# A four-layer megakernel in which TensorE multiplies the identity while it waits at the seams between stages

## The chip, the cores and the metric

The kernel runs on the 8 cores of one Trainium2 chip. Each core takes one of two sequences and one block of 128 of its 512 tokens for the output; the cores don't talk to each other. The metric is the device time in microseconds (us) of the slowest core. Engines: PE is TensorE (PEld its weight loads), DVE VectorE, ACT ScalarE, POOL GpSimd, SP the engine that issues the DMAs. PSUM has eight banks of 128 partitions x 2 KB.

## The reference

Four layers over x of 2 x 512 tokens x 256 features, each with a residual and a layer norm:

```python
x = _layernorm(x + _L0_attn_ref(x, w_qkv, w_o))       # 16 heads of 16, causal softmax
x = _layernorm(x + _L0_ffn_ref(x, ...))               # 16 heads of 128 with rotary positions, then 4 experts, top 2
x = _layernorm(x + _L1_attn_ref(x, ...))              # state space layer: norm, in_proj, conv of 4 taps, silu,
                                                      #   scan over 16 states, gate, out_proj
x = _layernorm(x + _L1_ffn_ref(x, Wr, Wg, Wu, Wd))    # 8 experts, top 2: silu(x Wg) * (x Wu), Wd
```

In the state space layer:

```python
def step(h, inp):
    dt_t, B_t, C_t, u_t = inp
    dA = jnp.exp(dt_t[..., None] * A)
    h = dA * h + (dt_t * u_t)[..., None] * B_t[:, None, :]
    return h, jnp.sum(h * C_t[:, None, :], axis=-1) + D_param * u_t
```

## The kernel before

The program is five blocks, one after the other, written out by hand for each engine. I call them stage A (attention with small heads), B (attention with rotary heads), M (4 experts), C (the state space layer) and D (8 experts). A block ends for every engine with a branch and a barrier over all five; the waits at it show in the profile as waits for PEq or POOLq at the block's line (L268 from A to B, L596 from B to M, L1007 from M to C, L1249 from C to D). Within a block the order on an engine is the order of its code, and semaphores order the engines among themselves. Stages A, B and M compute all 512 tokens (four tiles of 128, `NT = 4`); the end of C and all of D compute the core's own 128.

A seam looks alike each time. The last projection of a stage ends in PSUM. DVE adds the residual (`pre`), takes the statistics (L133, L135) and a variance (L120 or L128), POOL raises it to -1/2 (L155, L160), DVE scales (L146), PE turns the tokens with `transpose_tokens` (L173, eight transposes of 128x128 against `ident`), ACT and DVE evacuate them to `xT`, `xh` and `xl` (L179 to L196), and the barrier follows. The first PE work of the next stage is: in B the projections of queries and keys (`project`, L635 to L637, fp32 split into a high and a low part) which DVE rotates (L846, L850); in M the router (L1019, 16 matmuls of 4 columns), then the up projections (L1031 to L1033); in C the transposes themselves and the input projection (L1272 to L1274); in D the router (L1636) and the up projections (L1646). At the seam from M to C the scaling and shifting of tokens (L146, L1103, L1165) lies ahead of the barrier and the transposes behind it.

Stage C goes on as follows. DVE makes diagonal matrices of the taps (`c_dtap`, L1472) after `c_loaded`, a semaphore that counts eight DMAs issued at the start of the stage, `c_wout` the last; then it convolves three of the four channel tiles, and PE convolves the fourth (L1281). SiLU on ACT, and PE's projection to B, C and the step (L1288) follow. PE spreads B with the selector `sel` (L1313, 128x512 bf16) and C (L1340). In the loop over the 16 states ACT makes decays (L1431), DVE scans (L1531, L1540), POOL multiplies by C (L1596), and PE makes inputs (L1332) and sums over the states (`c_sum`, L1355). Behind the loop come the gate on DVE (L1551, L1555), the output projection (L1360), a norm, two transposes (L1365), and stage D.

Of the kernel before, what the change touches and what calls it, by code (L numbers as in the profile page):

```python
# [17 lines left out]
P = 128  # L18
# [3 lines left out]
NT = S // P  # L22
# [17 lines left out]
NS = 16  # L40
# [24 lines left out]
def build_program(nc, a, out):  # L65
    top = ExitStack()
    with top:
# [5 lines left out]
        def sem(name):  # L73
            if name not in sems:
                sems[name] = top.enter_context(nc.semaphore(name))
            return sems[name]
# [81 lines left out]
        def pool_rstd_twice(pool, n, tiles):  # L158
            pool.wait_ge(sem("var_twice"), 2 * n)
            pool.tensor_tensor(twice[:, :, tiles], twice[:, :, tiles], power[:, :, tiles],  # L160
                               ALU.pow).then_inc(sem("rstd_ready"), 1)


        def transpose_tokens(pe, src, src_ready, done, first_ready=None):
# [54 lines left out]
        with lay:  # L219
# [48 lines left out]
            with nc.Block() as blk:  # L268
# [23 lines left out]
                def _(pe):  # L292
# [108 lines left out]
                    for t in range(NT):  # L401
# [3 lines left out]
                        ins.then_inc(sem("a_oproj"), 1)  # L405
                    pe.wait_ge(sem("a_pre"), NT)
                    transpose_tokens(pe, nrm, sem("a_nrm"), sem("a_turn2"))

                @blk.scalar
# [161 lines left out]
        with lay:  # L571
# [24 lines left out]
            with nc.Block() as blk:  # L596
# [22 lines left out]
                def _(pe):  # L619
# [130 lines left out]
                    for t in range(NT - 1):  # L750
                        out_project(t, range(EARLY, B_H)).then_inc(sem("b_oproj"), 1)
                    out_project(NT - 1, range(4, B_H)).then_inc(sem("b_oproj"), 1)
                    pe.wait_ge(sem("b_h"), NT)
                    transpose_tokens(pe, nrm, sem("b_nrm"), sem("b_turn2"))

                @blk.scalar
# [239 lines left out]
        with lay:  # L996
# [10 lines left out]
            with nc.Block() as blk:  # L1007
# [6 lines left out]
                def _(pe):  # L1014
# [49 lines left out]
                    for e in range(2, MOE_B):  # L1064
                        ups(e)
                        downs(e - 1)
                    downs(MOE_B - 1)

                @blk.scalar
# [123 lines left out]
        with lay:  # L1193
# [55 lines left out]
            with nc.Block() as blk:  # L1249
# [13 lines left out]
                def _(pe):  # L1263
                    transpose_tokens(pe, nrm, sem("c_nrm"), sem("c_turn"), sem("m_kept"))


                    pe.wait_ge(sem("c_win_lo"), KD)
                    pe.wait_ge(sem("x_lo"), 6)
                    for m in range(KI):
# [5 lines left out]
                        ins.then_inc(sem("c_in"), 1)  # L1275

                    pe.wait_ge(sem("c_dtap"), TAPS)
                    pe.wait_ge(sem("c_zero"), 1)
# [6 lines left out]

                    for n, m in enumerate((0, 1, KI - 1, 2)):
                        pe.wait_ge(sem("c_xc"), n + 1)
                        ins = pe.matmul(bank[0][0:ROWS, :], wx[:, m, :], xc[:, m, :], start=(n == 0), stop=(n == KI - 1))  # L1288
# [32 lines left out]
                    def drive(r):  # L1321
# [12 lines left out]
                        ins.then_inc(sem("c_driven"), 1)  # L1334

                    pe.wait_ge(sem("c_split"), 1)
                    spread_b(0)
# [7 lines left out]
                    for n in range(NS + 2):  # L1345
                        if n < NS:
                            drive(2 * n)
                            if n == 0:
                                spread_b(1)
                            drive(2 * n + 1)  # L1350
                            if n + 2 < NS:
                                spread_b(n + 2)
                        if n >= 2:
                            pe.wait_ge(sem("c_hc"), n - 1)
                            pe.matmul(yacc[:, :], ident[:, :], hc[n % 2][:, :, :].rearrange("p m s -> p (m s)"),  # L1355
                                      start=(n == 2), stop=(n == NS + 1)).then_inc(sem("c_sum"), 1)

                    pe.wait_ge(sem("c_y"), 1)
                    for kt in range(KI):
                        ins = pe.matmul(bank[1][:, 0:D], gz[:, kt * P:(kt + 1) * P], wout[:, kt, :],  # L1360
                                        start=(kt == 0), stop=(kt == KI - 1))
                    ins.then_inc(sem("c_oproj"), 1)
                    pe.wait_ge(sem("c_res"), 1)
                    for kt in range(KD):
                        ins = pe.transpose(bank[2][:, kt * P:(kt + 1) * P], res[:, NT - 1, kt * P:(kt + 1) * P], ident[:, :])  # L1365
                    ins.then_inc(sem("c_turn2"), 1)

                @blk.scalar
# [460 lines left out]
```

## Time and profile before

| | us |
|---|---|
| three runs | 534.76, 537.63, 557.30 |
| median | 537.63 |
| the profiled execution | 535.34 |
| its span, core 0 (the slowest) | 533.4 |
| spans of the other cores | 521.5 to 530.8 |
| core 0: first matmul of A, B, M, C, D | 8.0, 114.7, 334.5, 376.8, 503.6 |

The span of a core is from its first to its last instruction. The profile gives for each stretch the clock that the chip granted to TensorE, as a share of 2.4 GHz: 1.00 is 2.4 GHz, 0.50 is 1.2 GHz, and what lies between is a stretch with some of each. Matmuls overlap: the length of a single one holds its latency, the distance of two starts is what one costs in a series. A wait in square brackets is the idle time of the engine just before the instruction, and who ended it.

### The profile page before, as it was taken

Reading aid. Unit: us, or ns where it says so; the run is one execution under the profiler, and the core shown is the slowest. Engines: PE = TensorE matmul, PEld = TensorE weight load, DVE = VectorE, ACT = ScalarE, POOL = GpSimd, SP = SyncE. Lnnn points to the kernel's source line nnn. Section 1 sums busy time; section 2 is a strip of 40 time slices with the busy share of each in tenths; the row PEclk is TensorE's granted clock in tenths of the full one; section 3 lists DMA queues with packets and bytes.
Section 4 is the critical chain, followed back from the end, with each engine's and each line's share of the span. In section 5 each row is a group of like instructions: output and inputs, shape, how many; then the busy total and the mean of one; then the engine's idle time right before and its main releaser. Section 6 shows DMA issues by size and latency. Waiting matters only on the chain. (4 is left out here: it accounts for less than half of the span.)

```text
span 533.4 us, 7747 instructions; the slowest of 8 cores (521.5 to 533.4 us)
## 1 busy us (share of the span) xinstructions
PE 431.8 (81%) x2544; PEld 317.9 (60%) x2544; DVE 354.8 (67%) x793; ACT 283.1 (53%) x690; POOL 209.8 (39%) x172
## 2 busy tenths in 40 slices
PE   3999998758889989889898997996575377776596
PEld 1565665636677767677677885785423365553354
DVE  0566566466969889898895305677466788886421
ACT  1657658213555666656655421323237799997221
POOL 1000000308676667765773001225000879896000
PEclk9989889978989999999998998589588589999599
DMA  7700000021431111021000000400495000000000
GB/s 188 209 2 2 1 2 1 1 59 62 116 103 60 32 49 41 21 79 41 1 1 2 1 1 0 159 0 2 108 300 202 0 2 0 2 1 0 1 0 11
DMA packets 16028, 24.81 MB, mean 47 GB/s; under 512 B 4431, under 2 KB 8531, under 8 KB 15732
## 3 DMA queue, kind: packets, MB, share of 16 engines
q1 hardware_dynamic: 15988, 24.32, 15.1%
q8 instruction: 21, 0.34, 0.3%
q14 instruction: 19, 0.16, 0.1%
HBM read 24.18 MB, written 0.13 MB: 46 GB/s over the span
## 5 line engine op out<-in xcount | busy, mean ns | idle before, releaser
L800 ACT ACTIVATE b_pr<-psum,b_nmax 128x128 f32<-128x128 f32 (+1 forms) x64 | 33.7, 527 | 55.8 <-DVE b_nmax L867 55.6
L901 POOL TENSOR_TENSOR b_qk<-b_part 128x512 f32<-128x512 f32 x32 | 43.2, 1354 | 40.1 <-DVE b_part L850 40.0
L1332 PEld LDWEIGHTS psum<-c_diag,c_duT 128*128 128x128 f32 x256 | 32.3, 204 | 31.0 <-ACT c_diag L1414 24.8
L1332 PE MATMUL psum<-c_diag,c_duT 128*128 128x128 f32 x256 | 35.2, 293 | 19.0 <-ACT c_diag L1414 13.6
L867 DVE TENSOR_REDUCE b_nmax<-psum 128x1 f32<-128x128 f32 (+1 forms) x64 | 31.3, 490 | 27.7 <-PE psum L666 26.5
L850 DVE SCALAR_TENSOR_TENSOR b_part<-psum,b_bqk,b_rope 64x512 f32<-64x512 f32 x64 | 48.0, 750 | 2.1
L875 DVE TENSOR_SCALAR b_pr<-b_pr,b_rsum 128x128 f32<-128x128 f32 (+1 forms) x64 | 47.7, 746 | 2.3
L909 POOL TENSOR_TENSOR b_qk_l<-b_qk,b_qk_h 128x512 fp32r<-128x512 f32 x32 | 41.1, 1297 | 15.4 <-ACT b_qk_h L785 11.8
L1588 POOL TENSOR_TENSOR c_dbu<-c_du,c_bs 128x512 f32<-128x512 f32 x32 | 40.3, 1279 | 7.1 <-ACT c_bs L1406 6.4
L635 PE MATMUL psum<-xh,b_wqk_h 128*128 128x512 f32 x64 | 29.0, 453 | 15.9 <-DVE b_part L850 11.4
L518 DVE TENSOR_REDUCE a_nmax<-psum 128x2 f32<-128x256 f32 (+3 forms) x32 | 26.3, 822 | 21.4 <-PE psum L345 21.0
L558 POOL TENSOR_TENSOR b_wqk_l<-b_wqk,b_wqk_h 128x512 fp32r<-128x512 f32 x2 | 2.5, 1264 | 96.3 <-ACT b_wqk_h L469 96.3
L458 ACT ACTIVATE a_pr<-psum,a_nmax 128x128 f32<-128x128 f32 (+3 forms) x64 | 33.1, 524 | 5.9 <-DVE a_nmax L518 5.4
L704 PE MATMUL psum<-b_wo,b_attT 128*128 128x256 f32 x128 | 30.7, 390 | 2.2 <-ACT b_attT L778 2.2
L354 PE MATMUL psum<-ident,a_pr 128*128 128x128 f32 x160 | 26.3, 299 | 4.6 <-DVE a_prT L525 4.5
L674 PE MATMUL psum<-ident,b_pr 128*128 128x128 f32 x160 | 28.6, 277 | 0.0
L663 PE MATMUL psum<-b_qk_h 128*128 128x128 f32 (+1 forms) x64 | 26.0, 407 | 2.9 <-POOL b_qk_l L909 2.9
L846 DVE SCALAR_TENSOR_TENSOR b_part<-psum,b_bqk,b_rope 128x512 f32<-128x512 f32 x32 | 23.8, 743 | 5.3 <-PE psum L637 5.0
L704 PEld LDWEIGHTS psum<-b_wo,b_attT 128*128 128x128 f32 x128 | 24.0, 195 | 5.2 <-issue 2.3
L637 PE MATMUL psum<-xl,b_wqk_h 128*128 128x512 f32 x64 | 26.4, 412 | 0.0
L636 PE MATMUL psum<-xh,b_wqk_l 128*128 128x512 f32 x64 | 26.3, 410 | 0.0
L155 POOL TENSOR_TENSOR rstd<-var_eps,power 128x2 f32<-128x2 f32 (+1 forms) x4 | 2.6, 651 | 59.8 <-DVE var_eps L120 59.8
(265 smaller groups left out, 1244.8 us busy)
## 6 DMA issues: line engine op xcount, KB each, us to landing
b_wqk<-in_b_wqk SPq DMA_DIRECT2D x16, 256.0 KB, 3.0
d_up<-in_d_wup SPq DMA_DIRECT2D x8, 512.0 KB, 11.6
b_wv<-in_b_wv SPq DMA_DIRECT2D x8, 256.0 KB, 2.7
b_wo<-in_b_wo SPq DMA_DIRECT2D x1, 2048.0 KB, 11.4
d_dn<-in_d_wdn SPq DMA_DIRECT2D x8, 256.0 KB, 11.7
a_wqkv<-in_a_wqkv SPq DMA_DIRECT2D x4, 384.0 KB, 6.6
b_rope<-in_b_rope SPq DMA_DIRECT2D x1, 1024.0 KB, 8.7
m_up<-in_m_wup SPq DMA_DIRECT2D x4, 256.0 KB, 3.2
```

Source lines behind the costliest of these rows:

```text
L458: act.activation(pr[s % 6][:, 0:w], sc_of(u, n)[:, 0:w], ACT.Exp, bias=nmax[:, s:s + 1], scale=1.0, accum_out=ssum[:, s:s + 1]).then_inc(s ...
L635: pe.matmul(x[:, :], wh, xh[:, kt, :], start=(kt == 0), stop=False)
L674: ins = pe.transpose(tp[s % 2][:, j * P:(j + 1) * P], pr[s % (LAG + 1)][:, j * P:(j + 1) * P], ident[:, :])
L704: ins = pe.matmul(op[t][:, 0:D], attT[:, h, t * P:(t + 1) * P], wo[:, h, :], start=(h == 0), stop=(h == B_H - 1))
L800: act.activation(pr[s % (LAG + 1)][:, 0:w], sc[s % 2][:, 0:w], ACT.Exp, bias=nmax[:, s:s + 1], scale=1.0, accum_out=ssum[:, s:s + 1]).then ...
L850: ins = v.scalar_tensor_tensor(out=t[lo:lo + half_p, 1, :], in0=xb_of(h, c)[hi:hi + half_p, :], scalar=bqk[lo:lo + half_p, c, 1, h:h + 1], ...
L867: v.tensor_reduce(nmax[:, s:s + 1], sc[s % 2][:, 0:w], AX.X, ALU.max, negate=True).then_inc(sem("b_max"), 1)
L875: v.tensor_scalar(p, p, rsum[:, s - 1:s], None, ALU.mult).then_inc(sem("b_pr"), 1)
L901: pool.tensor_tensor(qk[c][:, :], part[c][:, 0, :], part[c][:, 1, :], ALU.add).then_inc(sem("b_qk"), 1)
L909: pool.tensor_tensor(qk_l[h % 2][c][:, :], qk[c][:, :], qk_h[h % 2][c][:, :].bitcast(F32), ALU.subtract).then_inc(sem("b_qk_lo"), 1)
L1332: ins = pe.matmul(TURNED[r % 3][:, j * P:(j + 1) * P], duT[k][:, j * P:(j + 1) * P], diag[n % 2][:, j, :], start=True, stop=True)
L1588: pool.tensor_tensor(dbu[r % 4][:, :], du[:, m, :], bs[n % 2][:, :], ALU.mult).then_inc(sem("c_dbu"), 1)
```

## The change

A helper `keep_busy(pe, dst, n)` gives PE n matmuls, each with the bf16 identity as weights and the same identity, repeated four times (512 columns), as the moving matrix. They write a PSUM bank which nobody reads at that time, and signal nobody. It is called at 15 places, with 156 matmuls in all. The only new wait is one for `c_bs` at the end of the loop of stage C, since the ballast writes bank `bb` there, which ACT has to have read.

| place on PE | ballast |
|---|---|
| A, after the last sum with the residual (`a_pre`), before the transposes | 6 |
| A, after the transposes, before the barrier | 15 |
| B, after the output projection; after the transposes | 8; 12 |
| M, after the last down projection | 34 |
| C, after the transposes; after the input projection | 12; 12 |
| C, before the third and the fourth projection to B, C and step | 5; 5 |
| C, before the spread of B | 10 |
| C, before each of the last two sums of the loop | 6; 6 |
| C, before the output projection; after it; after the last transposes | 10; 11; 4 |

```diff
+        def keep_busy(pe, dst, n):
+
+            for _ in range(n):
+                pe.matmul(dst[:, :], ident_bf[:, :], ident_bf[:, :].unsqueeze(1).to_broadcast([P, NT, P]),
+                          start=True, stop=True)
...
                     pe.wait_ge(sem("a_pre"), NT)
+                    keep_busy(pe, bank[5], 6)
                     transpose_tokens(pe, nrm, sem("a_nrm"), sem("a_turn2"))
+                    keep_busy(pe, bank[5], 15)
...
                     out_project(NT - 1, range(4, B_H)).then_inc(sem("b_oproj"), 1)
+                    keep_busy(pe, bank[4], 8)
                     pe.wait_ge(sem("b_h"), NT)
                     transpose_tokens(pe, nrm, sem("b_nrm"), sem("b_turn2"))
+                    keep_busy(pe, bank[4], 12)
...
                     downs(MOE_B - 1)
+                    keep_busy(pe, bank[2], 34)
...
+                    keep_busy(pe, bank[3], 12)
                     pe.wait_ge(sem("c_win_lo"), KD)
                     pe.wait_ge(sem("x_lo"), 6)
...
+                    keep_busy(pe, bank[6], 12)
                     pe.wait_ge(sem("c_dtap"), TAPS)
...
                     for n, m in enumerate((0, 1, KI - 1, 2)):
+                        if n >= 2:
+                            keep_busy(pe, bank[6], 5)
                         pe.wait_ge(sem("c_xc"), n + 1)
...
+                    keep_busy(pe, bb, 10)
                     pe.wait_ge(sem("c_split"), 1)
...
+                        if n == NS:
+                            pe.wait_ge(sem("c_bs"), NS)
+                        if n >= NS:
+                            keep_busy(pe, bb, 6)
                         if n >= 2:
                             pe.wait_ge(sem("c_hc"), n - 1)
...
+                    keep_busy(pe, bb, 10)
                     pe.wait_ge(sem("c_y"), 1)
...
                     ins.then_inc(sem("c_oproj"), 1)
+                    keep_busy(pe, bank[3], 11)
                     pe.wait_ge(sem("c_res"), 1)
...
                     ins.then_inc(sem("c_turn2"), 1)
+                    keep_busy(pe, bank[3], 4)
```

In the order of the instructions (lines are those of the kernel that is shown; `waits` are semaphores). First PE at the seam from B to M, before the change: the output projection, the first and the last of the eight transposes (L173), the end of the block and the router (L1019).

```order
L704 MATMUL psum<-b_wo,b_attT 128x256 x20
L173 MATMUL psum<-ident,scratch 128x128 [waits b_nrm,b_h]
...
L173 MATMUL psum<-ident,scratch 128x128
L596 UNCONDITIONAL_BRANCH
L1013 UNCONDITIONAL_BRANCH [waits barrier_Pool_Activation_PE_DVE_SP_release]
L1019 MATMUL psum<-m_wr,scratch 128x4 [waits x_lo,m_small]
```

The same place after the change (L712, L179 and L1029 there, the ballast is L167):

```order
L712 MATMUL psum<-b_wo,b_attT 128x256 x20
L167 MATMUL psum<-ident_bf 128x512 x8
L179 MATMUL psum<-ident,scratch 128x128 [waits b_nrm,b_h]
...
L179 MATMUL psum<-ident,scratch 128x128
L167 MATMUL psum<-ident_bf 128x512 x12
L604 UNCONDITIONAL_BRANCH
L1023 UNCONDITIONAL_BRANCH [waits barrier_Pool_Activation_PE_DVE_SP_release]
L1029 MATMUL psum<-m_wr,scratch 128x4 [waits x_lo,m_small]
```

Nothing changes its place; eight matmuls that wait for nothing now stand ahead of the first transpose's waits, and twelve ahead of the barrier. Second, PE at the end of stage C, before the change: the last two inputs of the loop, the last three sums, the output projection, the transposes, the barrier and stage D's router.

```order
L1332 MATMUL psum<-c_diag,c_duT 128x128 [waits c_scan,c_diag]
L1332 MATMUL psum<-c_diag,c_duT 128x128 x3
L1355 MATMUL psum<-c_hc,ident 128x512 [waits c_hc] x3
L1360 MATMUL psum<-c_wout,c_gz 128x256 [waits c_y]
L1360 MATMUL psum<-c_wout,c_gz 128x256 x3
L1365 MATMUL psum<-ident,res 128x128 [waits c_res]
L1365 MATMUL psum<-ident,res 128x128
L1249 UNCONDITIONAL_BRANCH
L1631 UNCONDITIONAL_BRANCH [waits barrier_Pool_Activation_PE_DVE_SP_release]
L1636 MATMUL psum<-d_wr,scratch 128x8 [waits d_x,d_small]
```

After it:

```order
L1375 MATMUL psum<-c_hc,ident 128x512 [waits c_hc]
L167 MATMUL psum<-ident_bf 128x512 [waits c_bs]
L167 MATMUL psum<-ident_bf 128x512 x5
L1375 MATMUL psum<-c_hc,ident 128x512 [waits c_hc]
L167 MATMUL psum<-ident_bf 128x512 x6
L1375 MATMUL psum<-c_hc,ident 128x512 [waits c_hc]
L167 MATMUL psum<-ident_bf 128x512 x10
L1381 MATMUL psum<-c_wout,c_gz 128x256 [waits c_y]
L1381 MATMUL psum<-c_wout,c_gz 128x256 x3
L167 MATMUL psum<-ident_bf 128x512 x11
L1387 MATMUL psum<-ident,res 128x128 [waits c_res]
L1387 MATMUL psum<-ident,res 128x128
```

The last three sums, the output projection and the transposes, which stood in a row, now have ballast ahead of each of their waits but the first.

## Rows read from the trace of the kernel before

**Rows 1.** Spans of two cores, with the mean granted clock

```profile
core 0: 533.4 us, clock 0.906
...
core 5: 521.5 us, clock 0.923
```

**Rows 2.** The page: PE's busy time, and the granted clock in 40 slices

```profile
PE 431.8 (81%) x2544; PEld 317.9 (60%) x2544; DVE 354.8 (67%) x793; ACT 283.1 (53%) x690; POOL 209.8 (39%) x172
...
PEclk9989889978989999999998998589588589999599
```

**Rows 3.** Stretches of core 0: busy time by engine, PEclk, DMA

```profile
110.20:114.60 4.40, 0.00 (x0) 0.00 (x0) 3.81 (x8) 1.34 (x2) 0.00 (x0) 0.70 0.00 0
129.00:132.50 3.50, 3.50 (x11) 2.72 (x10) 0.92 (x4) 1.80 (x6) 3.03 (x3) 0.51 0.10 37
334.50:338.00 3.50, 3.48 (x17) 3.50 (x17) 0.00 (x0) 0.00 (x0) 0.00 (x0) 0.50 0.28 24
368.50:376.70 8.20, 0.00 (x0) 0.00 (x0) 7.08 (x21) 1.81 (x4) 2.90 (x3) 0.68 0.00 0
431.00:485.00 54.00, 40.41 (x246) 29.20 (x246) 47.20 (x162) 54.00 (x121) 49.60 (x40) 1.00 0.00 1
490.90:495.70 4.80, 2.08 (x2) 0.50 (x2) 1.81 (x5) 0.00 (x0) 0.76 (x1) 0.50 0.00 0
503.50:507.90 4.40, 4.29 (x8) 2.36 (x9) 2.50 (x18) 2.67 (x3) 0.00 (x0) 0.50 0.01 4
```

**Rows 4.** Timeline, seam A to B, core 0: start, length, instruction, [idle before]

```profile
108.15 0.67 PE L173 MATMUL psum<-ident,scratch 128*128 128x128 f32 x4 [1.87 <-DVE scratch L146]
...
114.66 0.76 PE L635 MATMUL psum<-xh,b_wqk_h 128*128 128x512 f32 x1 [4.52 <-PEq L268]
...
115.22 0.63 PE L636 MATMUL psum<-xh,b_wqk_l 128*128 128x512 f32 x1
...
115.65 0.63 PE L637 MATMUL psum<-xl,b_wqk_h 128*128 128x512 f32 x1
...
117.67 0.75 DVE L846 SCALAR_TENSOR_TENSOR b_part<-psum,b_bqk,b_rope 128x512 f32<-128x512 f32 x1 [3.48 <-PE psum L637]
...
118.95 0.39 PE L636 MATMUL psum<-xh,b_wqk_l 128*128 128x512 f32 x1
...
119.18 0.39 PE L637 MATMUL psum<-xl,b_wqk_h 128*128 128x512 f32 x1
```

**Rows 5.** Timeline at seam B to M, core 0

```profile
329.45 0.67 PE L173 MATMUL psum<-ident,scratch 128*128 128x128 f32 x4 [1.81 <-DVE scratch L146]
...
330.37 1.09 PE L173 MATMUL psum<-ident,scratch 128*128 128x128 f32 x4 [0.25 <-DVE scratch L146]
...
334.52 3.55 PE L1019 MATMUL psum<-m_wr,scratch 128*128 128x4 f32 x16 [3.07 <-PEq L596]
```

**Rows 6.** Timeline of the first part of stage C, core 0

```profile
376.80 1.94 PE L173 MATMUL psum<-ident,scratch 128*128 128x128 f32 x8 [8.35 <-PEq L1007]
...
390.89 0.87 DVE L1472 TENSOR_SCALAR c_dtap<-ident,c_cw 128x128 f32<-128x128 f32 x4 [8.59 <-DMA c_wout<-in_c_wout]
...
400.94 1.05 PE L1288 MATMUL psum<-c_xc,c_wx 128*33 128x512 f32 x2 [0.91 <-ACT c_xc L1377]
...
409.99 0.61 PE L1313 MATMUL psum<-c_bcs,c_sel 128*128 128x512 bf16 x1 [2.91 <-DVE c_bcs L1508]
```

**Rows 7.** Timeline of the end of stage C, core 0

```profile
491.71 2.08 PE L1355 MATMUL psum<-c_hc,ident 128*128 128x512 f32 x2 [1.80 <-POOL c_hc L1596]
...
495.73 3.78 PE L1360 MATMUL psum<-c_wout,c_gz 128*128 128x256 f32 x8 [1.94 <-DVE c_gz L1555]
...
501.96 0.69 PE L1365 MATMUL psum<-ident,res 128*128 128x128 f32 x2 [2.46 <-DVE res L1565]
...
503.61 0.99 PE L1636 MATMUL psum<-d_wr,scratch 128*128 128x8 f32 x4 [0.96 <-PEq L1249]
```

**Rows 8.** Timeline of core 5, the last sum of stage C

```profile
480.66 1.12 PE L1355 MATMUL psum<-c_hc,ident 128*128 128x512 f32 x2 [1.79 <-POOL c_hc L1596]
```

## What I predicted

> **What bounds the kernel now.** I read the spans of the cores first [rows 1]: the time is that of core 0, 533.4 us from first to last instruction, 12 us behind core 5, and the profiled execution took 535.34 us, so 1.9 us lie around the span. The page's slices [rows 2] come next. Under TensorE (PE) the row of the granted clock has full nines with isolated fives and eights; the fives stand at the seams: around 112 to 119 us, 330 to 344, 371 to 385, 409 to 429 and 491 to 508. Then I read single stretches of core 0 [rows 3]. From 110.2 to 114.6 PE does nothing and the clock falls (0.70 on average, that is from 2.4 to 1.2 GHz in the midst); in 368.5 to 376.7 it does nothing for 8.2 us and it falls too; from 490.9 to 507.9 everything runs at 1.2 GHz. In the long loop of stage C (431 to 485 us) PE is busy for 40.4 of 54 us and the clock stays at 1.00, so full activity isn't needed to hold it. The chain of waits doesn't reach back through a branch, so each seam was followed in the timeline.
>
> At a seam one chain runs through all engines: PE's last matmul, VectorE's (DVE's) statistics, GpSimd's (POOL's) power, DVE's scaling, PE's transposes, their evacuation, a branch with a barrier, PE's first matmul of the next stage. PE's pieces of that chain, and what follows until the clock is back, are what a full clock can shorten. A matmul of 512 columns starts every 0.43 us at 1.2 GHz (115.22 to 115.65) and every 0.23 us at 2.4 GHz (118.95 to 119.18) [rows 4].
>
> **The change part by part.** It adds 156 matmuls of 512 bf16 columns, and takes nothing away. The nearest row of the same shape is the spread of B, 0.61 us alone at 1.2 GHz [rows 6]; in a series I price each at the spacings above: 0.23 us, or 0.43 if the clock is low. One cost is a lower bound too: 512 columns at 2.4 GHz are 0.21 us. So the whole ballast is 36 us of PE time at full clock and 67 us at half. It lies on the path only where it ends later than the wait that it fills.
>
> Stage A to B. Six: 1.4 us in a wait of 1.87 us [rows 4]; the wait starts at the end of the output projection and the ballast some 0.5 us later, since it waits for DVE's last sum of the residual: +0.1. Fifteen: 3.5 us in a wait of 4.52 us, nothing [rows 4]. The gain: the first projection of stage B is six matmuls, which take 6 x 0.43 = 2.6 us now and 1.4 us at full clock; DVE waits 3.48 us for it and then works without a gap, so -1.2. The four other cold matmuls lie beside DVE: nothing.
>
> Stage B to M. Eight: 1.84 us in 1.81 us, +0.05. Twelve: 2.8 us in 3.07 us, nothing [rows 5]. Gains: the second four transposes took 1.09 us against 0.67 for the first four, of which I take 0.3. Sixteen router matmuls of 4 columns take 3.55 us at 1.2 GHz; everything in stage M hangs on their logits. At full clock they take half, 1.8 us, or, by the 0.17 us of a transpose at full clock, 2.7 us. So -0.9 to -1.8; I take -1.6, since they are bound by weight loads, which also halve. The up projections behind them run faster, but wait for the routing on DVE and ScalarE (ACT): -0.3. What PE gains there it waits for later, so a fall of the clock in the middle of stage M is as likely as before.
>
> Stage M to C. Thirty-four: 7.8 us in 8.35 us, nothing. Eight transposes in 1.94 us and the cold half of the input projection would give 0.9 and 1.8 us, but DVE's convolution starts only when the weights of the stage have landed: it sat idle for 8.59 us until the DMA of c_wout [rows 6]. The DMAs are issued at the start of the stage, 376.8 us, so 14.1 us of core 0 are fixed there whatever PE does: 0 gained. The cover is gone only if that DMA lands over 2 us sooner. Twelve before the input projection (2.8 us) and twelve behind it lie under the same DMA. Five and five between the last small projections: 1.15 us before the last, where PE waited 0.91 us for the last SiLU: +0.2. Ten before the spread of B: 2.3 us in 2.91 us, nothing.
>
> End of stage C. The last sum took 2.08 us on core 0 and 1.12 us on core 5, where the clock was still high [rows 7, 8]: -0.96. Its six ballast matmuls, 1.4 us, lie in a wait of 1.80 us. Ten: 2.3 us in 1.94 us, +0.4. The output projection, 3.78 us, halves: -1.9. Eleven: 2.5 us in 2.46 us, +0.1. Two transposes: -0.2. Four: 0.9 us in 0.96 us, +0.1.
>
> Stage D. From its first matmul to 507.9 us PE is busy 4.29 of 4.40 us at 0.50 [rows 3, 7], and it goes on without a gap to its last matmul, so half of that comes back: -2.2.
>
> Sum: gains 1.2 + 0.3 + 1.6 + 0.3 + 0.96 + 1.9 + 0.2 + 2.2 = 8.7, costs 0.1 + 0.05 + 0.2 + 0.4 + 0.1 + 0.1 = 0.95, net -7.7 us; at 0.21 us for each ballast matmul the costs are below 0.5 and the net -8.2. I take -8. Against the profiled execution that is 527.3 us, against the median of the runs (537.63 us, 2.3 us above it) 529.6 us. I say 528.
>
> One row speaks against the ballast. The clock fell during the second group of four transposes of seam B to M: the first four took 0.67 us and the second four, of the same shape, 1.09 us [rows 5]; transposes did not hold it. The Trainium skill says the same more sharply, on its page "TensorE: Matmul & The Clock Gate", Part 4: in transpose mode the clock gate doesn't count TensorE as busy. By that rule the transposes between two pieces of ballast are idle time; the third rival has its price.
>
> **The rivals.** First, slower: the ballast isn't counted as activity (an identity is nearly all zeros), and the clock falls where it fell. For it: no row of before has such a matmul in a series. Against it: the loop of stage C holds the clock with PE busy three quarters of the time [rows 3]. Then each piece that runs at 1.2 GHz outlasts its wait: fifteen, half of them cold, +0.4; twelve 5.2 in 3.07, +2.1; thirty-four, of which 13 fit before the fall, 12.0 in 8.35, +3.7; five and five +3.4; six 2.6 in 1.80, +0.8; ten 4.3 in 1.94, +2.4; eleven 4.7 in 2.46, +2.3; four 1.7 in 0.96, +0.8. That is +15.9 us: 553 us, 2.9% slower. It decides where the sum of overruns passes the gains that are left, and shows from the point at which the stretches from 369 to 377 us and from 488 to 503 us show 0.5 instead of 1.0.
>
> Second, more is won: on core 0 there are also single short stretches at 1.2 GHz which follow a seam, such as 129.0 to 132.5 us, PE busy all the time [rows 3]. Each costs up to half of 3.5 us where PE is the bound. If the earlier start of PE and the steady clock remove three of them, that is 5 us more: 523 us, 2.7% faster. For it: they come after the cold seams. Against it: PE also waits there for DVE and POOL, and the ballast does nothing about that.
>
> Third, the clock falls inside a seam all the same, since the ballast leaves it idle for a moment or because of the transposes. At B to M the gain of the router (1.6 us) would be lost and twelve matmuls would overrun by 2.1 us; with a half of that at one other seam the net is 8 - 5.5 = 2.5 us: 534 us, no change that can be told.
>
> Fourth, the ballast makes all eight cores' TensorE dense and a power limit takes the full rate down. The loop of stage C and the dense stretches on all cores show only full and half rate [rows 1, 3], so there is no row for it. If full rate fell by a fifth, each microsecond in which PE is the bound would take 0.25 us more; of the 431.8 us that PE is busy [rows 2] a fifth, 86 us, as the bound makes 21 us, and 21 - 8 = +13 us, 550 us. The Trainium skill has such a limiter on the same page, Part 1, with 13/16 of the clock once a third core of a die runs dense matmuls; no run here shows it.
>
> **How the numbers follow.** Forecast 528 us, chance 0.50, its own range 524 to 532. Second rival 0.23. Third 0.16. First 0.08. Fourth 0.03. A measurement of this kernel tells about 2% (10.8 us, that is 526.9 us) from no change. Faster by more needs a net of over 10.8 us: the second rival and a part of the forecast's upper end, 0.30. Slower by more: the first, and the fourth, 0.10. Within: 0.60. The range goes from 518 (the second rival with two more of the short stretches) to 535 us (the third), and leaves out the first and the fourth.
>
> **What would show it.** In the profile after, the granted clock is 1.0 between 107 and 125 us, 328 and 336, 369 and 380, and from 487 us to the last matmul. The first projection of stage B takes about 1.6 us to its first reader instead of 3.0; the router 1.8 instead of 3.55; the last sum 1.1; the output projection 1.9; stage D some 2 us less. DVE's wait for c_wout stays and grows by the time that PE is earlier. PE's waits after each piece of ballast are short and not negative: no reader on DVE starts later, counted from its own input, than before. I am wrong if the clock is at 0.5 where ballast runs, if the middle of stage C gets shorter (then the DMA was no cover), or if stage B or M spends more time at 1.2 GHz than before.

## The result, and the profile after

| | us |
|---|---|
| before, median of 21 runs | 535.0 |
| after, median of 21 runs | 528.07 |
| ratio of after to before | 0.9879, 95% interval 0.9864 to 0.9893 |
| profiled execution after | 529.58 |

The change saves 6.5 us, 1.2%: real, and short of the 2% from which I would call a kernel faster. The forecast was 528. Executions more than 1.5% above a kernel's fastest, in which mostly one whole die ran slower, are left out of ratios and counts. First the spans, with the mean granted clock, of three cores after:

```profile
core 0: 525.3 us, clock 0.954
...
core 2: 527.6 us, clock 0.910
...
core 7: 526.9 us, clock 0.957
```

Core 0 is 8.1 us shorter than in [rows 1], at 0.954 instead of 0.906. Core 2 is the slowest. It and core 3 show 0.910 and 0.911, where the other six cores show 0.954 to 0.970; that is taken up under "What the ballast at the seam from A to B brings", and until then I read core 0. The page, PE's busy time and the granted clock in 40 slices:

```profile
PE 465.6 (88%) x2694; PEld 336.0 (64%) x2700; DVE 350.1 (66%) x793; ACT 284.0 (54%) x690; POOL 210.0 (40%) x172
...
PEclk9899899997888888888889999979989779999999
```

The fives of [rows 2] are gone. In stage C a fall is left, the sevens (core 0 is at 0.50 from 411.8 to 425.4 us), which costs nothing that the traces show: from the end of the last projection to the last sum core 0 takes 90.9 us instead of 91.8, and the last sum alone accounts for that. The row of eights from 132 to 277 us, in stage B, is new; the page shows core 2. Core 0 in stretches, which answer to [rows 3] (seam A to B; the router and first up projections; the first down projections of stage M; seam M to C; end of C; start of D):

```profile
107.00:115.50 8.50, 6.65 (x33) 3.61 (x32) 5.21 (x13) 1.41 (x2) 1.11 (x1) 1.00 0.07 16
...
331.00:334.50 3.50, 3.29 (x20) 3.07 (x21) 1.00 (x7) 0.21 (x1) 0.00 (x0) 0.82 0.33 77
343.50:350.30 6.80, 6.08 (x26) 5.95 (x27) 5.38 (x13) 0.00 (x0) 1.37 (x1) 0.50 0.00 0
364.00:372.50 8.50, 7.53 (x36) 3.25 (x34) 7.29 (x22) 1.81 (x4) 3.13 (x4) 1.00 0.00 0
486.00:491.00 5.00, 4.67 (x18) 1.77 (x17) 2.40 (x9) 0.61 (x1) 1.26 (x1) 1.00 0.00 0
499.00:503.00 4.00, 4.00 (x11) 1.81 (x10) 3.11 (x17) 2.04 (x3) 0.00 (x0) 1.00 0.00 0
```

In four of these stretches (the seams A to B, M to C, the end of C, the start of D) the clock is at 1.00 throughout. In stage M it still falls, twice: behind the router, and at a worse place than before during the down projections of the first expert, with PE busy for 6.08 of 6.80 us. The seam from A to B in the timeline of core 0 (the ballast is L167):

```profile
106.11 1.47 PE L167 MATMUL psum<-ident_bf 128*128 128x512 bf16 x6 [0.52 <-DVE pre L550]
107.41 0.72 PE L179 MATMUL psum<-ident,scratch 128*128 128x128 f32 x4
...
109.30 3.40 PE L167 MATMUL psum<-ident_bf 128*128 128x512 bf16 x15
113.98 0.47 PE L643 MATMUL psum<-xh,b_wqk_h 128*128 128x512 f32 x1 [1.28 <-PEq L274]
...
115.72 0.75 DVE L856 SCALAR_TENSOR_TENSOR b_part<-psum,b_bqk,b_rope 128x512 f32<-128x512 f32 x1 [2.20 <-PE psum L645]
```

Both pieces end ahead of what PE waits for, and DVE waits 2.20 us for the first projection instead of 3.48 [rows 4]. The first part of stage C:

```profile
386.05 0.87 DVE L1495 TENSOR_SCALAR c_dtap<-ident,c_cw 128x128 f32<-128x128 f32 x4 [8.78 <-DMA c_wout<-in_c_wout]
...
392.30 2.02 PE L1303 MATMUL psum<-c_xc,c_wx 128*33 128x512 f32 x4
...
394.26 1.25 PE L167 MATMUL psum<-ident_bf 128*128 128x512 bf16 x5
395.41 0.63 ACT L1400 ACTIVATE c_xc<-c_conv 128x512 f32<-128x512 f32 x1 [1.61 <-DVE c_conv L1506]
395.44 1.05 PE L1303 MATMUL psum<-c_xc,c_wx 128*33 128x512 f32 x2
396.42 1.25 PE L167 MATMUL psum<-ident_bf 128*128 128x512 bf16 x5
397.60 1.05 PE L1303 MATMUL psum<-c_xc,c_wx 128*33 128x512 f32 x2
```

DVE still waits 8.8 us for the DMA, so PE's warm input projection bought nothing. But the last projection now starts at 397.60, although its input, the last SiLU, is there at 395.41 + 0.63 = 396.04; in [rows 6] it started right behind the SiLU. The end of stage C and the start of D:

```profile
488.39 1.12 PE L1375 MATMUL psum<-c_hc,ident 128*128 128x512 f32 x2 [0.33 <-POOL c_hc L1619]
489.35 2.32 PE L167 MATMUL psum<-ident_bf 128*128 128x512 bf16 x10
491.51 1.94 PE L1381 MATMUL psum<-c_wout,c_gz 128*128 128x256 f32 x8
493.28 2.54 PE L167 MATMUL psum<-ident_bf 128*128 128x512 bf16 x11
495.90 0.44 PE L1387 MATMUL psum<-ident,res 128*128 128x128 f32 x2
496.18 1.03 PE L167 MATMUL psum<-ident_bf 128*128 128x512 bf16 x4
497.65 0.58 PE L1659 MATMUL psum<-d_wr,scratch 128*128 128x8 f32 x4 [0.45 <-PEq L1260]
```

Against [rows 7] the last sum took 1.12 us instead of 2.08, the output projection 1.94 instead of 3.78.

Core 0's two spans by stretch, each from one first instruction to the next: first projection of B -1.29; evacuation at B to M -0.21; router to the second of the up projections -1.86; the rest of stage M +0.91; first transpose of C to the last projection +0.93 (the first tap came 0.58 sooner, and from there it took 1.50 longer); last sum -0.95; +0.06 ahead of the output projection; from it to the transposes -1.83; +0.10 to D; D -2.13. These make -6.3 us. The other -1.8 us (start, stages A and B) are not the change's: they vary as much from core to core, stage A (from its first matmul to the first transpose of the seam) from 95 to 101 us.

### The profile page after: what moved, and what is told of

It reads as the page before. It is cut to its first block and busy times, and to the rows that moved or that the text cites. A ratio compares the mean times of both kernels' runs of the same rounds, so it can differ in the third digit from the quotient of the medians.

```text
span 527.6 us, 8052 instructions; the slowest of 8 cores (515.3 to 527.6 us)
## 1 busy us (share of the span) xinstructions
PE 465.6 (88%) x2694; PEld 336.0 (64%) x2700; DVE 350.1 (66%) x793; ACT 284.0 (54%) x690; POOL 210.0 (40%) x172
## 5 line engine op out<-in xcount | busy, mean ns | idle before, releaser
L1347 PE MATMUL psum<-c_diag,c_duT 128*128 128x128 f32 x256 | 36.1, 298 | 18.1 <-ACT c_diag L1437 12.7
L885 DVE TENSOR_SCALAR b_pr<-b_pr,b_rsum 128x128 f32<-128x128 f32 (+1 forms) x64 | 42.4, 663 | 2.3
L167 PE MATMUL psum<-ident_bf 128*128 128x512 bf16 x156 | 36.2, 379 | 0.5 <-DVE pre L550 0.5
L643 PE MATMUL psum<-xh,b_wqk_h 128*128 128x512 f32 x64 | 30.5, 477 | 3.9 <-DVE b_part L860 2.6
L682 PE MATMUL psum<-ident,b_pr 128*128 128x128 f32 x160 | 31.2, 298 | 0.0
L712 PE MATMUL psum<-b_wo,b_attT 128*128 128x256 f32 x128 | 29.8, 382 | 1.3 <-ACT b_attT L788 1.3
L671 PE MATMUL psum<-b_qk_h 128*128 128x128 f32 (+1 forms) x64 | 27.7, 433 | 1.6 <-POOL b_qk_l L919 1.6
L360 PE MATMUL psum<-ident,a_pr 128*128 128x128 f32 x160 | 24.6, 284 | 4.4 <-DVE a_prT L533 4.3
L645 PE MATMUL psum<-xl,b_wqk_h 128*128 128x512 f32 x64 | 27.8, 434 | 0.0
L644 PE MATMUL psum<-xh,b_wqk_l 128*128 128x512 f32 x64 | 27.8, 434 | 0.0
L167 PEld LDWEIGHTS psum<-ident_bf 128*128 128x128 bf16 x156 | 14.8, 98 | 19.8 <-issue 3.7
```

The source lines that it names most:

```text
L167: pe.matmul(dst[:, :], ident_bf[:, :], ident_bf[:, :].unsqueeze(1).to_broadcast([P, NT, P]), start=True, stop=True)
L643: pe.matmul(x[:, :], wh, xh[:, kt, :], start=(kt == 0), stop=False)
L682: ins = pe.transpose(tp[s % 2][:, j * P:(j + 1) * P], pr[s % (LAG + 1)][:, j * P:(j + 1) * P], ident[:, :])
L885: v.tensor_scalar(p, p, rsum[:, s - 1:s], None, ALU.mult).then_inc(sem("b_pr"), 1)
L1347: ins = pe.matmul(TURNED[r % 3][:, j * P:(j + 1) * P], duT[k][:, j * P:(j + 1) * P], diag[n % 2][:, j, :], start=True, stop=True)
```

## The experiments

Ratios are to runs of the kernel before on the same chip. Diffs are against the changed kernel unless said otherwise; `...` marks lines left out. "The fives" are the two pieces of five matmuls between the last projections of stage C; e1, e2 and so on are the kernels of the experiments, by the numbers in their names.

### Without the two fives

```diff
                     for n, m in enumerate((0, 1, KI - 1, 2)):
-                        if n >= 2:
-                            keep_busy(pe, bank[6], 5)
```

> The changed kernel without the two pieces of five ballast matmuls between the last four projections to B, C and step; the other 146 stay. My theory: the second piece of five starts only after the third projection, which the last SiLU already overtakes, so the ten delay the last projection; from the end of PE's convolution to the end of the last projection core 0 took 1.76 us before and 3.27 us after, so this kernel is 1.5 us faster than the changed one: ratio to before 0.985 (the changed one has 0.988). Rival, my recorded price of +0.2 us: the stretch stays near 3.1 us, ratio 0.9875. Second rival: the clock falls there without ballast, and the gain of 1.5 us comes with a cold stretch that takes it back, ratio 0.988.

Measured: 0.9853 (0.982 to 0.9885). The ratio alone doesn't tell it from the changed kernel's 0.9879, but the traces do. From DVE's first tap to the end of the last projection it took 11.10 us on all eight cores before and here, and 12.60 us on all eight after: 1.50 us. The last projection on core 2:

```profile
396.32 0.63 ACT L1398 ACTIVATE c_xc<-c_conv 128x512 f32<-128x512 f32 x1 [1.61 <-DVE c_conv L1504]
...
397.00 1.05 PE L1301 MATMUL psum<-c_xc,c_wx 128*33 128x512 f32 x2 [0.91 <-ACT c_xc L1398]
```

PE waits 0.91 us for the SiLU again, as in [rows 6], and the clock is at 1.00 there without the ten. So they cost 1.5 us on this stretch. My recorded 0.2 us took one five against the wait ahead of the last projection. But after the change the first five holds the third projection back to 395.44, and the second five and the last projection queue behind it.

They also bought something, so the second rival was right in part. On cores 0, 5, 6 and 7 the clock now falls 1.0 to 1.1 us behind the last projection, for 10.2 us; after the change it fell no sooner than 10 us behind it on any core. Core 0 without the fives:

```profile
393.40:403.60 10.20, 10.20 (x37) 6.76 (x37) 7.20 (x13) 7.43 (x13) 0.00 (x0) 0.50 0.42 148
```

From the end of the last projection to the end of the last sum of the loop these four cores take 91.6 to 91.8 us, against 90.8 to 90.9 on the other four and on all eight after the change. So 0.7 to 0.9 of the 1.5 us are lost again where that fall comes. It came on three of sixteen cores in the traces of two later kernels without the fives (e5, e6).

### The change in three parts

The kernel before with only the five pieces from the last sums to stage D; only those at the seams A to B and B to M; only those from the end of stage M to the spread of B:

```diff
+                        if n >= NS:
+                            keep_busy(pe, bb, 6)
...
+                    keep_busy(pe, bb, 10)
+                    pe.wait_ge(sem("c_y"), 1)
...
+                    keep_busy(pe, bank[3], 11)
```

> The kernel before with only the five pieces at the end of stage C (6 and 6 before the last sums, 10, 11, 4). Theory by the stages of the two traces: last sum -0.95, output projection and norm up to the transposes -1.84, +0.1 to stage D, stage D -2.1 to -2.9; together -4.8 to -5.6 us, ratio 0.990. Rival: stage D's clock depends on what the whole program did before, and only a part of its 2 us comes: -3.5 us, ratio 0.9935.

Measured: 0.9924 (0.9902 to 0.9946), -4.1 us. Output projection to transposes 4.40 us on all eight cores instead of mostly 6.24, stage D 25.50 instead of 27.6 to 28.4. The theory's -4.8 lies inside the interval, its rival's -3.5 as well; the stretches decide for the theory, since stage D gave its 2.1 us and more on every core.

```diff
+                    keep_busy(pe, bank[5], 6)
                     transpose_tokens(pe, nrm, sem("a_nrm"), sem("a_turn2"))
+                    keep_busy(pe, bank[5], 15)
...
+                    keep_busy(pe, bank[4], 8)
                     pe.wait_ge(sem("b_h"), NT)
                     transpose_tokens(pe, nrm, sem("b_nrm"), sem("b_turn2"))
+                    keep_busy(pe, bank[4], 12)
```

> The kernel before with only the ballast at the seams A to B (6, 15) and B to M (8, 12). Theory: first projection of B -1.3 us, router -2.0 us, +0.3 to +0.9 given back inside stage M where the clock now falls at the downs of the first expert: -2.4 to -3.0 us, ratio 0.995. Rival: stage M gives all of it back, since its length goes by when the downs of expert 0 can start: -1.3 us, ratio 0.9975.

Measured: 0.9942 (0.9923 to 0.9961), -3.1 us: near the theory, while the rival's 0.9975 lies outside. Part of the agreement is chance: the last sums of stage C ran at full clock on all eight cores here, with no ballast near them, and on two of eight before, which is 0.95 us that the theory didn't have.

```diff
+                    keep_busy(pe, bank[2], 34)
...
+                    keep_busy(pe, bank[3], 12)
...
+                    keep_busy(pe, bank[6], 12)
...
+                        if n >= 2:
+                            keep_busy(pe, bank[6], 5)
...
+                    keep_busy(pe, bb, 10)
```

> The kernel before with only the ballast from the end of stage M to the spread of B (34, 12, 12, 5, 5, 10). Theory: the DMA of the eighth weight hides all that PE gains there (0), and the two pieces of five cost 1.5 us: 1.5 us slower than before, ratio 1.003. Rival, as recorded: 0 to +0.2 us, ratio 1.000. Second rival: the DMA is no full cover and the warm input projection brings 1 us or more, ratio 0.998 or below.

Measured: 1.0014 (0.9999 to 1.003), +0.75 us. The first tap to the last projection took 12.6 to 12.7 us again on every core, so the 1.5 us are there. What can account for the other half is the effect seen in e3: on seven of eight cores the last sums ran at full clock (5.76 us from the last input to the last sum, as with the ballast; on core 0 it was 6.71, as on six of eight cores before), although no ballast stood near them. So where the clock falls at the end of stage C seems to hang on what ran far ahead of it; how is open, and there is one trace of each kernel. The three parts add up to -0.76 - 0.58 + 0.14 = -1.20%, the whole change has -1.21%. But all three have the warm last sum, 0.95 us or 0.18% on most cores, which can be gained only once, and each interval is about 0.2% to either side, so this close a sum is partly chance. The 78 matmuls of this part, half of the ballast, brought nothing in sum.

### Is the DMA the cover?

The changed kernel without the fives and without the twelve behind the input projection; the first two of the eight DMAs signal a semaphore of their own, and DVE waits for them alone before the taps (ACT likewise before its SiLU of the channel tile that PE convolves, not shown):

```diff
+                    for dst, name in ((cw, "c_cw"), (cols, "c_cols")):
+                        sp.dma_start(dst[:], a[name]).then_inc(sem("c_first"), 16)
...
-                    v.wait_ge(sem("c_loaded"), SSM_SMALL)
+                    v.wait_ge(sem("c_first"), 32)
                     for k in range(TAPS):
...
+                    v.wait_ge(sem("c_loaded"), SSM_SMALL)
                     v.wait_ge(sem("c_bc"), 1)
```

> The changed kernel without the two fives and without the twelve behind the input projection, in which the two weights that the convolution needs (c_cw and c_cols, the first two DMAs of stage C) have a semaphore of their own, so that DVE starts on the taps without the other six. Theory: the DMA was the cover; from the first transpose of stage C to the first tap it takes 5 us instead of 9.5 to 14.1, from there DVE and PE set the pace, and the last projection ends about 17.5 us after the first transpose instead of 22.4 to 25.3: -5 to -8 us against the kernel without the fives, ratio 0.972 to 0.976. Rival: the two small DMAs land as late as the large ones, since the queues run side by side: no change, 0.985.

Measured: 0.9735 (0.9707 to 0.9763), 520 us, the lowest ratio of the study. PE and DVE on core 2:

```profile
366.65 1.07 PE L179 MATMUL psum<-ident,scratch 128*128 128x128 f32 x8 [0.99 <-PEq L1017]
...
371.30 0.87 DVE L1494 TENSOR_SCALAR c_dtap<-ident,c_cw 128x128 f32<-128x128 f32 x4
...
384.38 0.68 DVE L1515 TENSOR_TENSOR c_bc<-psum,c_live 33x512 f32<-33x512 f32 x1 [2.50 <-PE psum L1301]
```

The taps begin 4.65 us behind the first transpose, with no wait, instead of 9.5 to 14.1, and the last projection ends at +17.65 us on every core instead of +20.6 to +25.2. Then the kernel before, without ballast, with the same edit:

> The kernel before, without any ballast, with the same semaphore of its own for the first two DMAs. Theory: the cold transposes and the cold first half of the input projection now lie on the path; the last projection ends about 21 us after the first transpose (25.2 at most before): -3 to -4 us, ratio 0.993 to 0.995. The difference of this stretch to that of the changed kernel with the same semaphore, 2.5 to 4 us, is what the ballast from M to C is worth once the cover is gone. Rival: the clock doesn't matter there even so, since DVE's three convolutions set it: difference under 1 us.

Measured: 0.9892 (0.9867 to 0.9917), -5.8 us, more than the 3 to 4 us that I had expected. Its last projection ends at +19.7 to +20.0 us, not at +21. Here cold transposes count; the taps begin 5.42 us behind the first one, 0.77 us later than in e8:

```profile
372.28 1.94 PE L173 MATMUL psum<-ident,scratch 128*128 128x128 f32 x8 [8.35 <-PEq L1007]
...
377.70 0.87 DVE L1474 TENSOR_SCALAR c_dtap<-ident,c_cw 128x128 f32<-128x128 f32 x4
```

So the ballast from M to C is worth 0 under the DMA, and 19.75 - 17.65 = 2.1 us once it is out of the way; I had 0.9 + 1.8 = 2.7 us for the transposes and the cold half of the projection. One semaphore in the right place gains 1.1% alone, about as much as all 156 matmuls (1.2%), and together with all of them but the fives and the twelve 2.65%.

### What the ballast at the seam from A to B brings

Without the fives, 6 and 15 taken out as well:

```diff
-                    keep_busy(pe, bank[5], 6)
                     transpose_tokens(pe, nrm, sem("a_nrm"), sem("a_turn2"))
-                    keep_busy(pe, bank[5], 15)
```

> The changed kernel without the two fives and without the ballast at the seam from A to B (6 and 15). In the changed kernel, in the one without the fives and in the one with ballast at the first two seams alone, some pairs of cores run stage B at a granted clock of 0.8125 from about 117 us on (first to last score 180.2 to 180.6 us instead of 176.6 to 177.9); in the kernel before and in those without ballast at the seam from A to B no pair does. Theory: it is this seam's ballast that brings it, dense work on all cores at the start of stage B. Then no core shows a mean clock more than 0.035 below the highest of its run, the first projection takes 11.58 us again instead of 10.29 (+1.3 us), and up to 3 us of stage B come back on a pair that had it: ratio 0.983 to 0.988. Rival: the pairs come by chance or by another piece; they stay, and the ratio is 0.9853 + 0.0024 = 0.988.

Measured: 0.987 (0.9847 to 0.9893), no pair in any of six runs, and the first score 11.58 us behind the first projection again. Stage B after, cores 0 and 2 (columns as in [rows 3]):

```profile
core 0: us, PE busy (x) PEld busy (x) DVE busy (x) ACT busy (x) POOL busy (x), PEclk, DMA share, GB/s
120.00:270.00 150.00, 134.45 (x757) 105.77 (x756) 133.69 (x241) 90.22 (x234) 105.65 (x84) 0.98 0.17 50
...
core 2: us, PE busy (x) PEld busy (x) DVE busy (x) ACT busy (x) POOL busy (x), PEclk, DMA share, GB/s
120.00:270.00 150.00, 145.79 (x731) 116.05 (x730) 123.06 (x234) 88.04 (x226) 103.17 (x82) 0.81 0.18 51
```

and core 2 without the seam's ballast:

```profile
120.00:270.00 150.00, 134.34 (x763) 106.37 (x762) 130.40 (x238) 88.77 (x230) 104.46 (x83) 0.98 0.16 51
```

At 0.81 PE is busy 11 us longer in the same 150 us and does less; over the traces with this ballast, the stretch from first to last score takes 180.2 to 180.8 us on the cores at 0.81 and 176.6 to 178.1 on the others, some 3 us. In counts, over all kernels, by the mean clock of each core: a pair of neighbouring cores more than 0.035 below the highest clock of its run is in 36 of 48 executions with ballast at this seam, and in 2 of 74 without it. So the ballast makes the lower level common; why it comes on pairs, and why in some executions alone, the runs don't show. This ballast gains 1.3 us on every core and costs 3 us on a pair or more; taking it out changed no ratio that I could measure. The same on the fastest kernel:

> The kernel with the semaphore of its own for the first two DMAs of stage C, without the fives, without the twelve behind the input projection, and without the ballast at the seam from A to B. Against the same kernel with that ballast (0.9735): the first projection of B loses 1.3 us, and the pairs of cores at 0.8125 in stage B, which were slowest in several of its runs, are gone (3 us on those): ratio 0.971 to 0.976, with no core more than 0.035 below the highest clock of its run. Rival: the dense rest brings the pairs by itself, ratio 0.976 to 0.979.

Measured: 0.9748 (0.9719 to 0.9778), no pair in five runs. With the ballast it was 0.9735: the same.

### Ballast in stage M

Without the fives, with 256-column ballast in the second biases:

```diff
+                        keep_short(pe, down[3][:, D:], 5)
                         pe.wait_ge(sem("m_combT"), 1)
                         for t in range(NT):
...
+                            if t < NT - 1:
+                                keep_short(pe, down[3][:, D:], 2)
```

> The changed kernel without the two fives, with 11 ballast matmuls of 256 columns in stage M: five while PE waits for ACT's m_combT, and two behind each of the first three tiles of the second biases, into a part of the bank of the last down tile that nobody reads. Theory: the clock falls at the first down projections since the four transposes and eight matmuls of four rows ahead of them count for little, and 3.4 or 6.8 us at half clock there lie on the path; with ballast the downs of expert 0 run at 1.0 and the time from the first up projection to the last down goes from 29.4 to about 27.7 us: -1.7 us, ratio 0.982. Rival: DVE is the bound there (it works without a gap from the routing to the first downs), so the clock is held and the stage takes the same 29.4 us. Second rival: the clock falls all the same.

Measured: 0.9849 (0.9823 to 0.9875), as without it. The clock fell all the same, on six cores for 6.8 us instead of mostly 3.4, with PE busy throughout, and nearly so ahead of the fall as well. Core 0 in the two stretches:

```profile
335.10:341.90 6.80, 6.67 (x34) 4.02 (x33) 6.73 (x8) 4.84 (x9) 5.75 (x4) 1.00 0.11 45
...
341.90:348.70 6.80, 6.80 (x28) 6.06 (x29) 4.40 (x11) 0.00 (x0) 0.49 (x1) 0.50 0.00 0
```

On six cores the stage from the second up projection to the start of the last down took 31.7 us, 2.3 more than the 29.4 of most cores without it; on cores 1 and 3, where the earlier fall came 2 us behind the router's first matmul and no second one followed, 28.7 and 28.5. My theory was wrong: 11 matmuls among four thin transposes and eight matmuls of four rows did not hold the clock. A second try, on the kernel of e11, put dense work behind the router:

```diff
                     ins.then_inc(sem("m_logits"), 1)
+                    keep_busy(pe, bank[3], 6)
```

> The kernel e11 with six ballast matmuls of 512 columns (1.4 us) behind the router of stage M, ahead of the up projections. In the traces the clock falls 2 to 3 us behind the router's sixteen matmuls of four columns, during dense up projections. Theory: the fall answers to the router's thin stretch, which the six can't fill any more; the ups start 1.4 us later, the fall stays or moves, and stage M gets 0 to 1.4 us longer: ratio 0 to 0.003 above e11. Rival: six dense matmuls there keep the clock, the first fall (3.4 us at half clock, 1.7 us of PE time) is gone, and with it the second one at the downs: stage M 1 to 1.7 us shorter, ratio 0.002 to 0.003 below e11.

Measured: 0.9757 (0.9722 to 0.9792), against 0.9748 of e11. In e11 seven of eight cores fall 1.5 to 3.1 us behind the router's first matmul, and all eight once more at the first downs, six of them for 6.8 us. Here five cores have the early fall, and the later one lasts 6.8 us on one core only and 3.4 us on six. Router to last down took 32.0 us in the mean of the cores instead of 32.6, with 1.4 us of ballast in it. That is neither prediction, and no gain that a run can show. What sets the falls inside stage M stays open.

### Do transposes hold the clock?

The ballast replaced in all 15 places:

```diff
-            for _ in range(n):
-                pe.matmul(dst[:, :], ident_bf[:, :], ident_bf[:, :].unsqueeze(1).to_broadcast([P, NT, P]),
-                          start=True, stop=True)
+            for _ in range(2 * n):
+                pe.transpose(dst[:, 0:P], ident[:, :], ident[:, :])
```

> The changed kernel with another ballast: in each of the 15 places two transposes of 128 x 128 in fp32 against the identity for each matmul of 512 columns (312 instead of 156), which occupy about the same time at full clock (four took 0.67 us before). Theory, from the clock that fell during the second four transposes at the seam from B to M: transposes don't hold the clock, so it is at 0.5 in the first projection of B (11.58 us to the first score), in the router (4.4 us) and from the last sum to stage D (6.2 us for output projection and norm), and the ballast that ends cold delays the chain in places: ratio 1.000 to 1.015. Rival: any busy PE counts, and it comes out as the changed kernel: 0.988.

Measured: 0.9875 (0.9832 to 0.9919), the changed kernel's value; the rival was right. The seam from A to B on core 0, and the stretch around it:

```profile
106.24 0.66 PE L178 MATMUL psum<-ident,scratch 128*128 128x128 f32 x4
107.47 0.76 PE L178 MATMUL psum<-ident,scratch 128*128 128x128 f32 x4 [0.57 <-DVE scratch L146]
108.07 3.44 PE L167 MATMUL psum<-ident 128*128 128x128 f32 x30
112.84 0.47 PE L642 MATMUL psum<-xh,b_wqk_h 128*128 128x512 f32 x1 [1.33 <-PEq L273]
```

```profile
104.90:116.00 11.10, 9.20 (x65) 8.06 (x66) 7.42 (x18) 1.41 (x2) 1.11 (x1) 1.00 0.19 51
```

Some 50 transposes stand there one behind the other, and the clock is at 1.00; on core 0 the seams B to M, M to C and C to D look like that as well. By the mean clocks pairs of slower cores came too, in 4 of 5 runs. The Trainium skill, on its page "TensorE: Matmul & The Clock Gate", Part 4, has it that full clock doesn't engage for transpose mode. For these fp32 transposes (`pe.transpose`, which the trace lists as MATMUL, without its mode) the trace says otherwise.

## Why the prediction was right, and which of its steps were not

The mechanism was right: PE's activity at the seams holds the clock, the identity does as well as data, and pieces that fit their waits cost nothing. The first rival (ballast that doesn't count) fell. By steps:

- **Seam A to B.** -1.2 forecast, -1.29 measured. (The page of before has a seven there and not a five, as I wrote; the fall itself stands in [rows 3].) The +0.1 for the six didn't appear: the transposes start 0.50 us behind DVE's scaling, 0.55 before. What I left out is the 0.81 clock that this ballast brings; the fourth rival had the mechanism, at 0.03 and 13 us. It does come, on one to three pairs of cores rather than on all, and in stage B for 3 us.
- **Seam B to M.** Router -1.6 and ups -0.3 forecast, -1.86 measured to the second up projection on core 0 and -1.7 to -1.9 on the others. I had written that the clock would be at 1.0 from 328 to 336 us; on core 0 it fell at 333.3, 2.1 us behind the router's first matmul. I also wrote that a fall in the middle of stage M is as likely as before and put no price on it. It came at the first downs, which lie on the path. The rest of the stage got 0.9 us longer on core 0, and 0.3 us in the mean of the cores.
- **M to C and the first part of C.** 0 forecast, and shown: the DMA is the cover (e4 brings nothing there, e8 and e9 differ by 2.1 us once it is gone; I had priced that at 2.7).
- **The fives.** +0.2 forecast, +1.50 measured. This is the mis-sized term: of two pieces of ballast with an operation between them I compared only the second with its wait. One of my signs shows it: PE's wait after each piece was to be short and not negative, and the last projection starts 1.56 us after its input. What I also left out is that the clock can fall behind the last projection without them, which cost 0.7 to 0.9 us on four of eight cores (e1).
- **End of C and D.** Last sum -0.96 forecast and -0.95 measured (though e3 and e4 got it without ballast there, on eight and on seven cores); ten +0.4 forecast and +0.06 measured, since output projection to sum, 1.94 us before, is 2.00 after; output projection, eleven and transposes -1.9 + 0.1 forecast, -1.84 measured; +0.1 and +0.10; D -2.2 and -2.1 to -2.9.
- **The second rival** (fewer lone falls): stage B shows as many on core 0, 10.2 us at half clock in both, and its 5 us didn't come. **The third** leaned on the transposes of [rows 5]; e10 shows that transposes don't let the clock fall by themselves.

Net: -8 forecast, -6.5 measured. The fives (1.3 us more) and stage M (0.3 to 0.9) are over, the ten 0.3 under. That the median came out at the 528 that I said owes something to luck: I said 528 between 527.3 (from the profiled execution) and 529.6 (from the median of three runs), and the 21 runs put the kernel before at 535.0, not 537.63, which made up for the 1.5 us that I had forecast too much.

## What to carry to other kernels

Price ballast at each place by what waits behind it in PE's own queue, and where two pieces stand in one chain, add them up before comparing them with the last wait. Then ask what ends last at each seam: here 58 of the 156 matmuls (34, 12 and 12) warmed work that a DMA wait covered, and the semaphore that removed this wait was worth about as much as the whole ballast. Look at every core's clock before and after: more activity can gain at one seam and bring a lower clock to pairs of cores in the stage behind it.

## What the runs showed of the chip that I had not expected

- A third level of the granted clock, 0.81 of 2.4 GHz, on pairs of neighbouring cores, in stage B: on core 2 after the change from 117.6 to 277.8 us, 4 us behind the stage's first projection, with one fall to 0.50 in between. The ballast at the seam ahead of it made it common (36 of 48 executions instead of 2 of 74), at 3 us per affected core. The Trainium skill, on the page "TensorE: Matmul & The Clock Gate", Part 1, names a current limiter at 13/16 of the clock that takes a whole die and that all-zero operands don't trip. The level agrees; but in the profile after it took two cores of a die and left the other two at 0.98.
- fp32 transposes held full clock as 512-column matmuls did (e10).
- The clock fell behind a stretch of 6.80 us in which PE was busy for 6.67 (e6, core 0, 335.1 to 341.9 us), and stayed at 0.50 through 6.80 us in which PE was busy all the time. What PE ran ahead of the fall was up projections, then four transposes, eight matmuls with 4 rows, and 11 ballast matmuls of 256 columns.
- With ballast at the first two seams alone (e3), or from stage M to the spread of B alone (e4), the last sums of stage C, 80 us later or more, ran at full clock on eight and on seven cores instead of two. Why isn't shown.
